# One transformer block and a second attention on one core: fills placed anew, weight splits and unread products moved ahead

**Trace summary.** The page is one execution under the profiler, slowest core; times in us unless marked ns, Lnnn a source line. Parts: engine busy times, 40 slices in busy tenths (PEclk is TensorE's granted clock), DMA queues, the critical chain, the costliest instruction groups (busy, mean ns, idle before and its releaser), DMA issues.

```text
span 1109.2 us, 25763 instructions
## 1 busy us (share of the span) xinstructions
PE 1062.1 (96%) x9344; PEld 889.2 (80%) x9344; DVE 704.8 (64%) x1718; ACT 817.8 (74%) x2561; POOL 508.2 (46%) x553
## 2 busy tenths in 40 slices
PE   5999999999999899999999999999999999999998
PEld 4787888888788788788888888888877888788776
DVE  7767766666666376766666566765667656655553
ACT  6777877876686486877778777786788757777656
POOL 2444544544553254544545354453545444444433
PEclk9999999999999999999999999999999999999999
DMA  9301000000000000000000000000000000000000
GB/s 245 104 1 43 2 4 2 1 1 7 5 2 7 7 2 5 1 8 7 2 5 2 7 7 1 5 1 13 2 5 2 7 1 2 1 1 2 7 1 14
DMA packets 13555, 15.13 MB, mean 14 GB/s; under 512 B 3252, under 2 KB 11192, under 8 KB 13432
## 3 DMA queue, kind: packets, MB, share of 16 engines
q1 hardware_dynamic: 12776, 11.19, 3.8%
q10 hardware_dynamic: 656, 2.31, 0.6%
HBM read 12.18 MB, written 1.31 MB: 12 GB/s over the span
## 4 chain that ended last, share of the span: by engine, by line
PE 77%; ACT 9%; DVE 8%; issue 5%; POOL 0%; DMA 0%; ACTq 0%; DVEq 0%
PE s_bank L1078 14%; PE t_bank L1094 12%; PE o_bank L1139 12%; PE pa L1030 10%; PE y_bank L1157 7%; ACT prob L570 6%; PE pb L1030 5%; DVE nmax L747 3%; PE pa L1038 3%; PE pb L1225 2%; PE pb L1038 2%; PE o_bank L1129 1%; ACT pT L585 1%; DVE qk_lo L815 1%; PE pa L1237 1%
## 5 line engine op out<-in xcount | busy, mean ns | idle before, releaser
L484 POOL TENSOR_TENSOR prob<-prob,rinv 128x512 f32<-128x512 f32 (+2 forms) x416 | 424.8, 1042 | 544.2 <-DVE rinv L755 544.2
L570 ACT ACTIVATE prob<-s_bank,nmax 128x256 f32<-128x256 f32 (+2 forms) x832 | 382.9, 473 | 200.7 <-DVE nmax L747 199.7
L747 DVE TENSOR_REDUCE nmax<-s_bank 128x2 f32<-128x512 f32 (+2 forms) x416 | 266.8, 683 | 114.4 <-PE s_bank L1078 113.2
L585 ACT ACTIVATE pT<-t_bank 128x512 f32<-128x512 f32 (+1 forms) x416 | 224.4, 601 | 27.2 <-PE t_bank L1094 25.1
L1094 PE MATMUL t_bank<-ident,prob 128*128 128x128 f32 (+2 forms) x1664 | 215.6, 272 | 1.0 <-POOL prob L484 0.8
L1094 PEld LDWEIGHTS t_bank<-ident,prob 128*128 128x128 f32 (+2 forms) x1664 | 185.5, 141 | 8.2 <-issue 3.2
L570 ACT ACTIVATION_READ_ACCUMULATOR prob<-s_bank,nmax 128x1 f32 (+1 forms) x832 | 169.1, 203 | 0.0
L1139 PE MATMUL o_bank<-pT,val_buf 128*64 128x256 f32 x1280 | 156.8, 386 | 1.4 <-ACT pT L585 1.4
L755 DVE RECIPROCAL rinv<-rsum 128x2 f32<-128x2 f32 (+1 forms) x416 | 64.8, 162 | 146.9 <-ACT prob L570 145.4
L815 DVE TENSOR_TENSOR qk_lo<-pa,qk_hi 128x512 fp32r<-128x512 f32 x148 | 102.2, 690 | 37.2 <-ACT qk_hi L597 36.5
L1139 PEld LDWEIGHTS o_bank<-pT,val_buf 128*64 128x64 f32 x1280 | 84.3, 136 | 50.7 <-issue 3.8
(11 more groups left out here) (236 smaller groups left out, 1848.0 us busy)
## 6 DMA issues: line engine op xcount, KB each, us to landing
wo<-in_w_o SPq DMA_DIRECT2D x2, 800.0 KB, 14.2
xs<-in_x SPq DMA_DIRECT2D x8, 160.0 KB, 2.3
second_buf<-in_w_main ACTq DMA_DIRECT2D x2, 640.0 KB, 4.0
out<-o_sb SPq DMA_DIRECT2D x8, 160.0 KB, 1.9
second_buf<-in_w_ctx SPq DMA_DIRECT2D x1, 960.0 KB, 13.7
second_buf<-in_w_rem ACTq DMA_DIRECT2D x2, 480.0 KB, 5.1
ctx_in<-in_ctx SPq DMA_DIRECT2D x8, 96.0 KB, 2.1
wf<-in_w_f SPq DMA_DIRECT2D x1, 400.0 KB
```

The lines of the kernel that those rows point to most:

```text
L484: pool.tensor_tensor(p, p, r, ALU.mult).then_inc(sems["norm_ready"], 1)
L570: last = act.activation(prob[0:min(q, P), i % RING, t * k:t * k + k], s_bank[i % 2][0:min(q, P), t * TOK:t * TOK + k], ACT.Exp, bias=nmax[ ...
L585: act.activation(pT[:, i % RINGT, :, 0:width], src, ACT.Copy).then_inc(sems["pT_ready"], 1)
L747: dve.tensor_reduce(nmax[0:q, i % RINGT, :], s_bank[i % 2][0:q, :].rearrange("p (t k) -> p t k", t=2)[:, :, 0:k], AX.X, ALU.max, negate=Tr ...
```

**Starting point.**

| | before |
|---|---|
| median of 3 runs (lowest, highest) | 1109.07 us (1106.12, 1110.56) |
| profiled execution: its time, its span | 1111.05 us, 1109.2 us |
| TensorE matmul busy over the span | 1062.1 us (96%) |
| ScalarE, VectorE, GpSimd busy | 817.8, 704.8, 508.2 us |
| TensorE busy in 0 to 20 us, 20 to 45 us, 45 to 130 us | 9.11, 22.23, 79.98 us |
| TensorE busy in 420 to 540 us | 118.27 of 120 us |
| TensorE busy in 1000 to 1109 us | 100.45 of 109 us |
| first TensorE transpose; first projection (`qk0`) | 6.10 us; 11.54 us, after an idle 4.30 us that VectorE's `x_st` ended |

**Task.**

```python
x = cross_attention(ln(x, g1, be1), ln(x, g1, be1), wq1, wk1, wv1, wo1, bo1) + x   # "self", 20 heads of 64
x = cross_attention(ln(x, g2, be2), context, wq2, wk2, wv2, wo2, bo2) + x          # "cross", 20 heads of 64
x = geglu_ff(ln(x, g3, be3), w_ff1, b_ff1, w_ff2, b_ff2) + x                       # gate: a * gelu(g), 640 wide
# second layer, 8 heads of 20
hs     = mha(x @ Wq, enc @ Wk, enc @ Wv)                     # "enc": the first 252 context tokens
ca_hs1 = mha((ca.T @ Wq_ca)[index], x, x)                    # "ca": the last 4 context tokens
ca_hs2 = mha(ca_hs1 @ Wq, ca @ Wk_ca, ca @ Wv_ca)
out    = (hs + ca_hs2) @ Wout + b_out + x
```

**Modification.** Four things. In the tables, the self slots of a steady period get the final product in slot 2 (it was in the first ca slot) and the five gate products one slot later each, `blocks` goes to the first ca slot, and cross slots 2 and 3 exchange fills, with three self slots losing the step `pt`; in the fourth period one slot exchanges the banks of its two fills. On VectorE, the splits of the context, `q2` and `f1` weights go from the end of a slot to the place ahead of its two inverses, main part ahead of the first and remaining rows ahead of the second. At the start, `low_halves(0, 0)` goes ahead of the split of the first K weights, and the first Q product waits for the Q weights alone. And 19 products that nobody reads are put on TensorE, 10 ahead of the first transpose and 9 behind it.

```diff
@@ -52,11 +52,11 @@
 
 
 STEADY = [
-    ("self", 0, ["v0+0 qk4+0 low2-2 pt+0", "qk5+0 ff0-2 pt+0", "qk6+0 ff1-2 pt+0", "qk7+0 ff2-2", "qk8+0 ff3-2", "qk9+0 ff4-2",
-                 "v2_0-1 blocks-2", "k2_0-1 v2_1-1", "q2_0-1 y2-2", "v2_2-1 x3T-2"]),
-    ("ca", -2, ["k2_1-1 final-3 stats0+1", "q2_1-1 cq1T-1 var0+1 sum1+0"]),
-    ("cross", -1, ["q2T-2 v2_3-1 var1+0 pt+0", "q2_2-1 v2p-2 rows0+1 pt+0", "k2_2-1 ln0T+1 res0+1 pt+0", "q2_3-1 cq2-2 low0+1",
-                   "k2_3-1 s2-2 outres-2", "q2_4-1 v2_4-1 s2exp-2", "k2_4-1 v1+1 s2norm-2 rows1+0", "ln1T+0 p2T-2 res1+0 pt+0",
+    ("self", 0, ["v0+0 qk4+0 low2-2 pt+0", "qk5+0 ff0-2", "qk6+0 final-3", "qk7+0 ff1-2", "qk8+0 ff2-2", "qk9+0 ff3-2",
+                 "v2_0-1 ff4-2", "k2_0-1 v2_1-1", "q2_0-1 y2-2", "v2_2-1 x3T-2"]),
+    ("ca", -2, ["k2_1-1 blocks-2 stats0+1", "q2_1-1 cq1T-1 var0+1 sum1+0"]),
+    ("cross", -1, ["q2T-2 v2_3-1 var1+0 pt+0", "q2_2-1 v2p-2 rows0+1 pt+0", "k2_2-1 cq2-2", "q2_3-1 ln0T+1 res0+1",
+                   "k2_3-1 s2-2 outres-2 low0+1", "q2_4-1 v2_4-1 s2exp-2", "k2_4-1 v1+1 s2norm-2 rows1+0", "ln1T+0 p2T-2 res1+0 pt+0",
                    "qk0+1 c2T-2 low1+0", "qk1+1 c2w-2"]),
     ("enc", -2, ["ctx+0 v2+1", "qk2+1 qk3+1 sum2-1 var2-1", "v3+1 v4+1 rows2-1 pt+0", "keyT-1 ln2T-1 res2-1"]),
 ]
@@ -86,7 +86,7 @@
                  "qk9+0 v3+0", "k2_0-1 v4+0", "q2_0-1 y2-2", "p2T-3 x3T-2"]),
     ("none", 0, ["c2T-3 v2_0-1"]),
     ("ca", -2, ["k2_1-1 c2w-3 stats0+1", "q2_1-1 cq1T-1 var0+1 sum1+0"]),
-    ("none", 0, ["final-3 v2_1-1", "blocks-2 v2_2-1"]),
+    ("none", 0, ["v2_1-1 final-3", "blocks-2 v2_2-1"]),
     STEADY[2],
     STEADY[3],
 ]
@@ -725,11 +725,15 @@
 
             def split_low_half(i, half):
                 c = slice(half * HALF, (half + 1) * HALF)
-                lo = slice(REM, 2 * REM)
                 sc = DH ** -0.5 if i == W_Q2 else 1.0
                 dve.wait_ge(w_hi_ready, MAIN[i] + half)
                 dve.scalar_tensor_tensor(out=w_lo[:, i, c], in0=stage[i][0][:, c], scalar=sc, in1=w_hi[:, i, c].bitcast(F32),
                                          op0=ALU.mult, op1=ALU.subtract).then_inc(w_lo_ready, 1)
+
+            def split_low_half_rows(i, half):
+                c = slice(half * HALF, (half + 1) * HALF)
+                lo = slice(REM, 2 * REM)
+                sc = DH ** -0.5 if i == W_Q2 else 1.0
                 dve.wait_ge(w_st_ready, REST[i] + half)
                 dve.scalar_tensor_tensor(out=w_st[lo, i, c], in0=stage[i][1][lo, c], scalar=sc, in1=w_st[lo, i, c].bitcast(F32),
                                          op0=ALU.mult, op1=ALU.subtract).then_inc(w_lo_ready, 1)
@@ -938,9 +942,9 @@
             dve.wait_ge(cols_loaded, 16)
             affine(0, 0)
             split_low_rows(W_Q1, 0)
+            low_halves(0, 0)
             split_low(W_K1, 0)
             split_low_rows(W_K1, 0)
-            low_halves(0, 0)
             split_low(W_V1, 0)
             split_low_rows(W_V1, 0)
             take_low("qk0", 0)
@@ -976,6 +980,12 @@
                 for n, u in enumerate(slot.units):
                     for k, b in due:
                         ln_rows(k, b, n)
+                    for half in range(2):
+                        if n == 0 and slot.due(f"wctx{half}") is not None:
+                            split_low_ctx(half)
+                        for name, w in (("wq2", W_Q2), ("wf1", W_F1)):
+                            if slot.due(f"{name}{half}") is not None:
+                                (split_low_half, split_low_half_rows)[n](w, half)
                     inverse(u)
                 for _, name, b in slot.fills:
                     if name in LNS and slot.due(f"rows{name[2]}") is not None:
@@ -1007,13 +1017,6 @@
                         ln_sums(k, slot.due(f"sum{k}"))
                         if slot.due(f"var{k}") is not None:
                             ln_variance(k, slot.due(f"var{k}"))
-                for half in range(2):
-                    if slot.due(f"wctx{half}") is not None:
-                        split_low_ctx(half)
-                    if slot.due(f"wq2{half}") is not None:
-                        split_low_half(W_Q2, half)
-                    if slot.due(f"wf1{half}") is not None:
-                        split_low_half(W_F1, half)
 
 
         @block.tensor
@@ -1165,10 +1168,14 @@
                 wait_pos(pe, bank_name + "_taken", number(name, b) - 1)
                 if name[:2] == "qk":
                     c = slice(int(name[2]) * P, (int(name[2]) + 1) * P)
-                    if (name, b) in (("qk0", 0), ("qk4", 0)):
-                        pe.wait_ge(w_lo_ready, 2 * PIECES.index((W_K1, int(name == "qk4"))) + 2)
+                    if (name, b) == ("qk0", 0):
+                        pe.wait_ge(w_lo_ready, 2 * PIECES.index((W_Q1, 0)) + 2)
+                    if (name, b) == ("qk4", 0):
+                        pe.wait_ge(w_lo_ready, 2 * PIECES.index((W_K1, 1)) + 2)
                     pe.wait_ge(sems["lo_ready0"], 2 * b + 2)
                     split_product(bank_[:, 0:TOK], 0, W_Q1, c, False)
+                    if (name, b) == ("qk0", 0):
+                        pe.wait_ge(w_lo_ready, 2 * PIECES.index((W_K1, 0)) + 2)
                     last = split_product(bank_[:, TOK:2 * TOK], 0, W_K1, c, False)
                 elif name[:3] == "q2_":
                     if (name, b) == ("q2_0", 0):
@@ -1293,17 +1300,20 @@
                                          skip_group_check=True)
                 last.then_inc(sems[bank_name + "_ready"], 1)
 
-            fill("pb", "ln0T", 0)
-            fill("pa", "qk0", 0)
-            fill("pb", "qk1", 0)
-
             def keep_busy(i, n):
 
                 if n:
                     wait_pos(pe, "y_taken", sum(s.due(f"sum{k}") is not None for s in SLOTS[:i] for k in (1, 2)))
                 for _ in range(n):
-                    pe.matmul(y_bank[:, TT * DIM:TT * DIM + CTX], ident[:], ident[:, 0:CTX], start=False, stop=False,
+                    pe.matmul(y_bank[:, TT * DIM:TT * DIM + CTX], ident[:], ident[:, 0:CTX], start=(i == 0), stop=False,
                               skip_group_check=True)
+
+
+            keep_busy(0, 10)
+            fill("pb", "ln0T", 0)
+            keep_busy(0, 9)
+            fill("pa", "qk0", 0)
+            fill("pb", "qk1", 0)
 
             for i, slot in enumerate(SLOTS):
                 keep_busy(i, slot.keep[0])
```

**Outcome.** New time over old: 0.9976, so close to no change.

| | before | after |
|---|---|---|
| median (lowest, highest) | 1108.96 us (1105.94, 1110.56) | 1105.46 us (1103.55, 1109.86) |
| ratio, 95% interval | | 0.9976 (0.9967 to 0.9986) |
| span of the profiled execution | 1109.2 us | 1104.1 us |
| first projection; first scores; first row maxima | 11.54; 15.25; 16.93 us | 10.68; 15.94; 17.63 us |

A forecast was written before the change was run, and what follows sets the result against it. TensorE was taken to bound the kernel, with some 47 us idle to win from. Terms of 1.7 us (start), 2.4 and 1 us (splits) and 2 us (fill order) were summed as 7 us, giving 1102 us, range 1095 to 1109.

The forecast's parts named there:

- TensorE bounds the kernel, and its idle time is all there is to win: Whole kernel: TensorE is busy 1062 of 1109 us, so a new order can win only from some 47 us idle.
- Q products ahead of the K weights, and unread products for the faster pace: At the start: four products leave the path, 0.85 us; faster pace up to first scores, 2 us more; 1.7 us taken.
- The context splits hidden behind the exponentials: Two splits of 1.49 us each, moved into VectorE's idle time ahead of the inverses: about 1.2 us each hidden, 2.4 us.
- The q2 and f1 splits: Should hide like the context splits, but where TensorE is busier: 1 us for all of them.
- The tables: New fill order takes the final product's 1.4 us bank wait and part of the scores' 5.0 us for exponentials: 2 us.
- The strongest way to slower, y2 waiting for its last gate product: TensorE waits 1 us in each of four periods and ScalarE absorbs the start's gains: 1113 us; chance of slower 0.08.

**Why the forecast had the direction right and twice the size.**

The kernel became 0.24% faster; the prediction had given more than 0.5% a chance of 0.56, and a change within 0.5%, which came, one of 0.36. The main cause of what was won is the move of the weight splits and the new tables: in the traces 2.4 and 2.1 us. The start lost 1.1 us in the traces. Together this is 3.4 us, against 3.5 us by the medians and 2.7 us by the ratio (interval 1.6 to 3.7). That the first two agree so well is luck: 0.7 of the 1.1 us is a load that landed late in the one profile of the changed kernel, and without it the traces give 4.1 us, somewhat above that interval. The rest of that difference was not traced.

The main cause of what is missing is at the start, where 1.7 us were forecast and nothing came; another 1 us is missing from the splits. ScalarE has to copy the first Q and K product before the first scores can run, and in its queue that copy stands behind the split of a later part of the Q weights, which waits for its load. In the changed kernel the product was there at about 12.8 us and the copy began at 14.59 us. With the copies of the first two products put ahead of that split, and the next K split put behind the first slot's exponentials, the changed kernel takes 1102.98 us instead of 1105.46; with the start part taken out it takes 1105.20, the same.

Point by point:

- *TensorE bounds the kernel, and its idle time is all there is to win.* Held where idle time was the matter: between 20 and 130 us it fell from 7.8 to 5.3 us, and the lead there grew by 2.4 us. But the busy time is not fixed. A fall of the clock at 294 us cost the kernel before 1.5 us in its profile while TensorE worked, and what the unread products were to bring is busy time too.
- *Q products ahead of the K weights, and unread products for the faster pace: 1.7 us.* This is the step that failed. Both mechanisms worked on TensorE: the projections ran 0.12 us apart instead of 0.21 and ended 1.6 us earlier. But the step counted TensorE's path alone, up to the first scores, and those also need ScalarE's copy and VectorE's low half. That ScalarE might absorb the gain the prediction did say, but only inside its case for a slower kernel, and the sum has no term for it. In five kernels with ScalarE's queue as it was, the first scores came 2.83 to 2.84 us behind the start of that weight split, with or without the start part. The idle 2.23 us that TensorE then had also cost the pace that the unread products had brought: from 15.9 to 21.6 us it ran at 0.21 us a product, while over an idle 0.48 us, in the kernel with the two copies put ahead, it kept 0.12 us. So the changed kernel's second slot was 1.1 us behind the kernel before, 0.7 us of it because its weights came 0.7 us later in that profile and 0.4 us for the lost pace. The size was right where ScalarE's queue is out of the way: with the two copies ahead of the split, taking the start part out costs 1.7 us in the medians and 2.0 us in the traces.
- *The context splits hidden behind the exponentials: 2.4 us.* The mechanism was right, the term too large. At first 2.33 us were won in two slots, but 1.4 us of it went back in the next two, where TensorE then worked without a gap (10.00 us of 46 to 56 us, against 9.51 before); 0.9 us stayed.
- *The q2 and f1 splits: 1 us.* They gave 1.5 us. All splits together: 2.4 us where 3.4 were forecast.
- *The tables: 2 us, with a wait of 1.4 us in the fourth period to go.* The size came out, 0.75 us in each of three periods less 0.16 us in the fourth, but partly by luck, as the largest item of it failed. The wait did not go: the exchange of the two fills only gave it to the other one, and `v2_1` waits 1.44 us for its bank where `final` did. What came instead is the scores' wait for exponentials, 1.7 us instead of 5.0 over the middle of the kernel, less 1.8 us more of waits for `pa`. Which of the moves in the tables did it was not separated. Read from the diff, four of the five gate products move one slot later (`ff0` stays), and two self slots and one cross slot lose the step `pt`.
- *The strongest way to slower, y2 waiting for its last gate product.* It did not come: no wait of `y2` is among TensorE's waits after. In the first steady period the last gate product starts on VectorE at 489.82 us, 0.25 us behind the first product of `y2`, but `y2` reads it last, from about 491.6 us. The price given for it does not follow from the prediction's own terms either: 1113 us is 1109 plus four waits of 1 us with nothing won elsewhere, while only the start was taken to be absorbed, and the gate products move in three periods, not four.

The profiles differ by 5.0 us and the medians by 3.5. Of the 5.0 us, 1.5 us is a fall of the clock that the profile of before happens to have at 294 us. With the new tables alone it stood after 300 us instead, and the changed kernel without the unread products had it between 290 and 300 us, too, at the same granted clock of 0.83. It is not a gain of the change.

By the Trainium skill, page "TensorE: Matmul & The Clock Gate", section "What's actually happening", the clock has two levels, 1.2 and 2.4 GHz, and how many of a kernel's first products run at the lower one varies between runs of one kernel. The traces show two levels, 0.21 and 0.12 us for a product of 256 columns. That the falls differ between runs of one kernel the run times show: in 31 runs of the kernel before, the mean granted clock lay between 0.992 and 1.0, and the span was 1104.2 to 1105.1 us in the five runs at 1.0 and 1112.2 to 1112.3 us in the three at 0.992.

**What to carry to other kernels.**

When work is moved earlier, follow it through every engine that it passes on its way, and look in each one's queue at what stands ahead of it, above all at anything that waits for a load: ScalarE's copy began 1.8 us late here behind a split that stood ahead of it and waited for its load. Two things that hide each other (here a late product and a late copy) win little alone and 2 us together, so a change that shows nothing may need its other half. And a faster pace that work ahead of it has brought can be lost in the next wait: here it was gone behind an idle 2.23 us of TensorE and was kept over one of 0.48 us. Where runs scatter by more than a change is worth, compare those of equal mean clock.

**What was not expected of the hardware.**

The granted clock falls also in the middle of a busy stretch: from 290 to 300 us before TensorE was busy 9.34 of 10 us, with idle gaps of 0.22 and 0.44 us, and the clock was 0.83; the fall cost 1.5 us against the same instructions after at 1.00. Seven of the eight profiles have such a fall between 360 and 380 us and seven between 960 and 980 us; the one without the latter, the changed kernel with ScalarE's copies put ahead, has one at 830 us. What sets off such a fall was not tried. The clock's row does not tell everything: before, it says 1.00 from 10 to 20 us, although the products are 0.21 us apart until 17 us.

And the load that gates the start, issued at 4.55 us in each of the five profiles with ScalarE's queue as it was, landed anywhere from 11.88 to 13.09 us. So a single profile of the start is uncertain by 1.2 us, where the change was to win 1.7 us.
